# A decoder layer on one core: fixed engine orders for 16 tiles in place of rounds, banks chosen tile by tile, two load queues, and a causal mask in quarter-array products

## The edit

The loop of rounds goes. Every engine has one function for each piece of work (`do_q1(n)`, `do_negmax(n)`, ...), and a written list of calls for all 16 tiles, different on each engine. The list runs self-attention of tiles 0 to 11 first, then mixes the cross-attention and feed-forward of earlier tiles with the rest. Each kind of result has a table of banks, one for each tile, and waits for a bank's last reader stand in TensorE's list where they are needed. The buffers for the scores, exponentials and feed-forward rows become two deep, those of x six and those of the context three. The weights of the attention are loaded on two queues (SyncE's and ScalarE's), in another order. The mask's four products of 128 x 128 by 256 columns become eight quarter products of 64 x 64 by 256 columns, two for each bank, at rows 0 or 64 and columns 0 and 64 of the array. TensorE's list has 40 more idle products at the start and 142 between the last tiles' products (`hold_clock`).

```diff
-XT_A, QK_1, V_1, PT_0, PT_1, PV_A, OT_A, Y_A = 7, 5, 6, 6, 5, 6, 5, 6
...
+XT_A = (1, 2, 0, 3, 0, 7, 3, 5, 4, 6, 4, 7, 3, 4, 0, 0)
+QK_1 = (1, 2, 0, 2, 0, 7, 7, 4, 4, 5, 4, 7, 3, 4, 0, 1)
...
-        xin, ctx_sb = ring("xin", [P, C], copies=4), ring("ctx_sb", [P, CC, P])
+        xin, ctx_sb = ring("xin", [P, C], copies=6), ring("ctx_sb", [P, CC, P], copies=3)
...
-        scA, probA = ring("scA", [P, PC, CC * P], copies=1), ring("probA", [P, PC, CC * P], copies=1)
+        scA, probA = ring("scA", [P, PC, CC * P]), ring("probA", [P, PC, CC * P])
...
-        def rounds(body):
-            for i in range(NT + 25):
-                body(i)
...
+            load_x(0)
+            load("wk1", w_sb["wk1"], wk1)
+            load_x(1)
+            load("wk2", w_sb["wk2"], wk2)
+            load("wo1", w_sb["wo1"], wo1)
+            load("wq2", w_sb["wq2"], wq2)
+            load_x(2)
+            load_x(3)
+            load("wgu", wgu_f, wgu)
+            load("wdn", wdn_f, wdn)
...
         @block.scalar
+            load("wq1", wq1)
+            load("wv1", wv1)
+            act.dma_start(ctx_sb(0)[:], ctxT[0]).then_inc(ctx_loaded[0], 16)
+            load("wv2", wv2)
...
             def masks(banks):
-                for k in banks:
-                    last = pe.matmul(bank(k, CC * P), identb[:], causal_q[:], start=True, stop=False,
-                                     skip_group_check=True)
+                for j, k in enumerate(banks):
+                    r = S * (j % 2)
+                    for b in range(NB):
+                        last = pe.matmul(bank(k, CC * P)[b * S:(b + 1) * S, :], identb[r:r + S, r:r + S],
+                                         causal_q[r:r + S, :], start=True, stop=False, skip_group_check=True,
+                                         tile_position=(r, b * S))
...
+            hold_clock(24, 7)
+            hold_clock(40, 7)
+            do_k2(0); do_xn_t_A(0); do_v2(0); do_q1(0); do_v1(0); do_k1(0); pe.wait_ge(sems["v2_b_ready"], 1)
...
+            pe.wait_ge(sems["sub1_done"], 5); do_mask(5); do_p_t_0(4); do_scores0(5); do_scores1(5)
+            pe.wait_ge(sems["x1_ready"], 4); do_p_t_1(4); pe.wait_ge(sems["pT0_ready"], 5); do_q1(7); do_pvA(4)
...
+            pe.wait_ge(sems["sub0_done"], 12); do_stB(0); pe.wait_ge(sems["onA_ready"], 10); do_p_t_1(11)
...
+            hold_clock(17, 6)
+            do_down(12)
+            hold_clock(41, 6)
+            do_xq_t(14); do_up0(14); do_up1(14); do_xq_t(15)
+            hold_clock(26, 6)
+            pe.wait_ge(sems["h0_done"], 15); do_up0(15); pe.wait_ge(sems["h1_done"], 15); do_up1(15); do_h_t(13)
+            hold_clock(17, 6)
+            do_down(13)
+            hold_clock(11, 6)
+            pe.wait_ge(sems["h1_done"], 16); do_h_t(14)
+            hold_clock(15, 7)
+            do_down(14); do_h_t(15)
+            hold_clock(15, 7)
+            do_down(15)
```

More of the change, by code:

```diff
@@ L39, with score_set @@
 E_HI, E_LO = float(np.exp(CLIP * SCALE)), float(np.exp(-CLIP * SCALE))
-XT_A, QK_1, V_1, PT_0, PT_1, PV_A, OT_A, Y_A = 7, 5, 6, 6, 5, 6, 5, 6
[L43 to L48, removed]
+def score_set(first, step):
+    return tuple(first + step * k for k in range(PC))
+XT_A = (1, 2, 0, 3, 0, 7, 3, 5, 4, 6, 4, 7, 3, 4, 0, 0)
+QK_1 = (1, 2, 0, 2, 0, 7, 7, 4, 4, 5, 4, 7, 3, 4, 0, 1)
+V_1 = (3, 3, 3, 1, 2, 7, 7, 7, 7, 4, 7, 5, 2, 6, 4, 7)
+SC_A = tuple(score_set(*k) for k in ((4, 1), (4, 1), (3, 1), (3, 1), (0, 1), (0, 1), (0, 1), (0, 1), (0, 1), (0, 1), (0, 1), (0, 1), (0, 1), (0, 1), (1, 1), (3, 1)))
+PT_0 = (1, 0, 2, 3, 4, 7, 5, 7, 6, 6, 5, 5, 6, 0, 7, 2)
+PT_1 = (3, 7, 1, 4, 5, 5, 7, 5, 4, 4, 4, 6, 4, 5, 2, 0)
+PV_A = (1, 7, 1, 4, 5, 5, 4, 7, 5, 6, 0, 4, 7, 7, 0, 6)
+OT_A = (1, 7, 1, 4, 6, 6, 5, 5, 6, 4, 2, 7, 2, 5, 2, 0)
+Y_A = (1, 7, 1, 5, 5, 4, 6, 4, 6, 6, 7, 1, 7, 5, 2, 0)
+XT_B = (5, 5, 7, 6, 7, 4, 7, 0, 5, 5, 4, 7, 4, 3, 6, 7)
+Q_2 = (4, 5, 7, 4, 4, 1, 5, 1, 6, 4, 0, 0, 7, 3, 5, 4)
+K_2 = (0, 0, 4, 5, 6, 7, 2, 2, 2, 4, 4, 7, 2, 2, 1, 6)
+V_2 = (2, 3, 4, 7, 6, 0, 5, 0, 2, 5, 5, 2, 4, 1, 7, 7)
+SC_B = tuple(score_set(*k) for k in ((0, 1), (0, 1), (0, 1), (0, 1), (2, 1), (2, 1), (0, 1), (0, 1), (0, 1), (2, 1), (0, 1), (1, 1), (0, 1), (0, 1), (1, 1), (1, 1)))
+PV_B = (4, 5, 7, 1, 2, 7, 4, 4, 5, 2, 4, 5, 6, 4, 0, 1)
+OT_B = (6, 6, 6, 1, 2, 2, 4, 7, 4, 5, 0, 5, 5, 0, 0, 1)
+Y_B = (5, 6, 4, 6, 0, 2, 4, 4, 0, 5, 0, 1, 4, 4, 0, 1)
+XQT = (0, 6, 6, 7, 7, 3, 5, 3, 1, 5, 6, 0, 0, 5, 1, 5)
+UP_0 = ((1, 0), (4, 5), (6, 7), (5, 6), (7, 4), (7, 5), (7, 1), (5, 0), (5, 7), (4, 7), (4, 7), (0, 7), (0, 6), (5, 0), (1, 7), (1, 7))
+UP_1 = ((6, 2), (5, 7), (1, 3), (3, 4), (0, 1), (0, 1), (6, 1), (4, 6), (1, 2), (5, 1), (0, 1), (1, 2), (7, 5), (1, 7), (2, 0), (0, 2))
+H_T = (7, 1, 6, 7, 5, 0, 6, 0, 5, 6, 5, 5, 2, 5, 0, 5)
+DOWN = (7, 0, 1, 7, 7, 6, 5, 3, 5, 7, 5, 5, 2, 5, 0, 5)
+W_SUM = 2
+BV_T = 1
+BV_Y = 0
 def decoder_layer(nc, xs, ctxT, mask, wq1, wk1, wv1, wo1, wq2, wk2, wv2, wo2, vectors, wgu, wdn,
@@ L157, in decoder_layer @@
         sems = {n: sem(n) for n in names}
-        x_loaded = [sem(f"x_loaded_{k}") for k in range(4)]
-        ctx_loaded = [sem(f"ctx_loaded_{k}") for k in range(2)]
+        x_loaded = [sem(f"x_loaded_{k}") for k in range(6)]
+        ctx_loaded = [sem(f"ctx_loaded_{k}") for k in range(3)]
         out_stored = [sem(f"out_stored_{k}") for k in range(2)]
[L162 to L168, removed]
@@ L182, in _, with load @@
         def _(sp):
[L183 to L190, removed]
+            def load(n, dst, src):
@@ L191, in _, with load_x @@
                 sp.dma_start(dst[:], src).then_inc(s_w[n], 16)
-            for n in (2, 3):
+            def load_x(n):
                 sp.dma_start(xin(n)[:], xs[n]).then_inc(x_loaded[n], 16)
[L194 to L208, removed]
@@ L301, in _, with do_vepsA, do_rstdA, do_vepsB @@
-            rounds(body)
+            def do_vepsA(n):
+                pool.wait_ge(sems["mvA"], n + 1)
+                pool.tensor_scalar(vepsA(n)[:], mvA(n)[:, 1:2], EPS, None, ALU.add)\
+                    .then_inc(sems["vepsA"], 1)
+            def do_rstdA(n):
+                pool.wait_ge(sems["vepsA"], n + 1)
+                pool.tensor_tensor(rstdA(n)[:], vepsA(n)[:], nhalf[:], ALU.pow)\
+                    .then_inc(sems["rstdA"], 1)
+            def do_vepsB(n):
+                pool.wait_ge(sems["mvB"], n + 1)
+                pool.tensor_scalar(vepsB(n)[:], mvB(n)[:, 1:2], EPS, None, ALU.add)\
+                    .then_inc(sems["vepsB"], 1)
@@ new lines, in do_rstdB, with do_x1b @@
+            def do_rstdB(n):
+                pool.wait_ge(sems["vepsB"], n + 1)
+                pool.tensor_tensor(rstdB(n)[:], vepsB(n)[:], nhalf[:], ALU.pow)\
+                    .then_inc(sems["rstdB"], 1)
+            def do_x1b(n):
+                pool.wait_ge(sems["x1_ready"], n + 1)
+                if n >= 2:
+                    pool.wait_ge(sems["x2_ready"], n - 1)
+                pool.tensor_tensor(x1b(n)[:], x1(n)[:], beta_sb, ALU.add)\
+                    .then_inc(sems["x1b_ready"], 1)
@@ new lines, in do_clip, with do_vepsD, do_rstdD @@
+            def do_clip(n):
+                pool.wait_ge(sems["expB_done"], n + 1)
+                pool.tensor_scalar(probB(n)[:], expB(n)[:], hi_all[:, n:n + 1], E_LO, ALU.min, ALU.max)\
+                    .then_inc(sems["clip_done"], 1)
+            def do_vepsD(n):
+                pool.wait_ge(sems["mvD"], n + 1)
+                pool.tensor_scalar(vepsD(n)[:], mvD(n)[:, 1:2], EPS, None, ALU.add)\
+                    .then_inc(sems["vepsD"], 1)
+            def do_rstdD(n):
+                pool.wait_ge(sems["vepsD"], n + 1)
+                pool.tensor_tensor(rstdD(n)[:], vepsD(n)[:], nhalf[:], ALU.pow)\
+                    .then_inc(sems["rstdD"], 1)
@@ new lines, in do_vepsC, with do_rstdC @@
+            def do_vepsC(n):
+                pool.wait_ge(sems["mvC"], n + 1)
+                pool.tensor_scalar(vepsC(n)[:], mvC(n)[:, 1:2], EPS, None, ALU.add)\
+                    .then_inc(sems["vepsC"], 1)
+            def do_rstdC(n):
+                pool.wait_ge(sems["vepsC"], n + 1)
+                pool.tensor_tensor(rstdC(n)[:], vepsC(n)[:], nhalf[:], ALU.pow)\
+                    .then_inc(sems["rstdC"], 1)
+            mask_and_first_ones()
+            do_vepsA(0); do_rstdA(0)
@@ L661, in _, with do_xn_t_A, do_q1, do_k1 @@
-            rounds(body)
+            def do_xn_t_A(n):
+                pe.wait_ge(sems["xnA_ready"], n + 1)
+                transposes(bank(XT_A[n]), xnA(n), CC, ident)\
+                    .then_inc(sems["xn_t_A"], 1)
+            def do_q1(n):
+                if n == 0:
+                    pe.wait_ge(s_w["wq1"], 16)
+                pe.wait_ge(sems["xnT_A_ready"], n + 1)
+                project_t(bank(QK_1[n])[:, 0:C], xnTA(n), w_sb["wq1"])
+            def do_k1(n):
+                if n == 0:
+                    pe.wait_ge(s_w["wk1"], 16)
+                project_t(bank(QK_1[n])[:, C:2 * C], xnTA(n), w_sb["wk1"])\
```

(217 more changed lines are left out.)

1144 lines of the change are left out of this document (589 added, 555 removed).

## What the kernel has to compute

```python
x = x + attn(layernorm(x), Wq, Wk, Wv, Wo)                      # causal, softmax
x = x + xattn(layernorm(x), ctx, mask, Wq, bq, ..., ln_gamma, ln_beta, residual_scale)
x = x + ffn(layernorm(x), w_gate_up, w_down)

def attn(x, Wq, Wk, Wv, Wo):
    ...
    att = jnp.einsum('bhqd,bhkd->bhqk', q, k) / jnp.sqrt(D)
    att = softmax(jnp.where(causal, att, -jnp.inf))
    return jnp.einsum('bhqk,bhkd->bhqd', att, v)... @ Wo.T

def xattn(h, ctx, mask, ...):
    scores = clip(where(mask, clip(q @ k.T / scale, -50, 50), -1e4), -50, 50)
    delta = clip(residual_scale, 0, 0.3) * (softmax(scores) @ v @ Wo.T + bo)
    return layernorm(delta) * ln_gamma + ln_beta

def ffn(x, w_gate_up, w_down):                                  # bitlinear: quantised weights, rounded rows
    a, b = split(bitlinear(x, w_gate_up), 2)
    return bitlinear(silu(a) * b, w_down)
```

## Where the time went without the edit

| | before |
|---|---|
| median of 3 runs | 326.51 us |
| the profiled execution, its own time | 326.56 us |
| its span in the trace | 324.8 us |
| TensorE products, busy | 281.0 us (87%) |
| VectorE, busy | 258.1 us (79%) |
| ScalarE, busy | 213.2 us (66%) |
| GpSimd, busy | 93.2 us (29%) |
| HBM read, written | 9.97 MB, 2.10 MB |

### One profiled run, no edit

The page is one execution under the profiler, slowest core; times in us unless marked ns, Lnnn a source line. Parts: engine busy times, 40 slices in busy tenths (PEclk is TensorE's granted clock), DMA queues, the critical chain, the costliest instruction groups (busy, mean ns, idle before and its releaser), DMA issues.

```text
span 324.8 us, 8782 instructions
## 1 busy us (share of the span) xinstructions
PE 281.0 (87%) x3570; PEld 224.7 (69%) x3586; DVE 258.1 (79%) x696; ACT 213.2 (66%) x469; POOL 93.2 (29%) x187
## 2 busy tenths in 40 slices
PE   3738989899999999999999999999999999966333
PEld 3626778687878787869696969687877878744212
DVE  3243999998989898989898989898988979767560
ACT  1232577777787869595959595968787777753212
POOL 7100054232424242424141414142322323232200
PEclk9975899999999999999999999999999999998575
DMA  8930000001010101010101010101001010000000
GB/s 273 420 118 0 16 20 19 18 18 34 16 37 16 34 18 35 16 35 18 34 18 34 19 34 7 42 6 35 18 5 33 0 35 3 18 1 18 0 16 16
DMA packets 8680, 12.63 MB, mean 39 GB/s; under 512 B 1088, under 2 KB 7232, under 8 KB 8384
## 3 DMA queue, kind: packets, MB, share of 16 engines
q1 hardware_dynamic: 8352, 11.54, 10.3%
q10 hardware_dynamic: 288, 0.54, 0.5%
HBM read 9.97 MB, written 2.10 MB: 37 GB/s over the span
## 4 chain that ended last, share of the span: by engine, by line
PE 46%; ACT 37%; DVE 7%; DMA 4%; issue 2%; SPq 2%; POOL 1%; POOLq 0%; ACTq 0%; DVEq 0%
PE psum L449 15%; PE psum L455 10%; PE psum L461 10%; PE psum L491 5%; ACT expB L427 5%; PE psum L483 4%; ACT hT L379 4%; DMA xin<-in_xs 4%; ACT th L419 3%; ACT kbd L362 2%; ACT qbd L389 2%; PE psum L466 2%; ACT probA L413 2%; ACT xnTB L374 2%; ACT kbd L364 2%
## 5 line engine op out<-in xcount | busy, mean ns | idle before, releaser
L260 POOL TENSOR_SCALAR probB<-expB,hi_all 128x1024 f32<-128x1024 f32 x16 | 17.9, 1121 | 106.9 <-ACT expB L427 106.9
L499 PE MATMUL psum<-wgu_q,xqT 128*128 128x512 bf16 x112 | 30.0, 387 | 3.0 <-DVE scA L869 1.0
L362 ACT ACTIVATE kbd<-psum,head 128x256 f32<-128x256 f32 x16 | 7.6, 474 | 30.7 <-PE psum L455 30.7
L330 ACT ACTIVATE oTB<-psum 128x256 f32<-128x256 f32 x16 | 6.1, 384 | 27.5 <-PE psum L461 27.5
L353 ACT ACTIVATE hr<-hh,codedc,hsc 128x1024 f32<-128x1024 f32 x16 | 19.9, 1242 | 5.5 <-DVE hsc L769 5.4
L461 PE MATMUL psum<-ident,probA 128*128 128x128 f32 x128 | 17.6, 283 | 5.8 <-ACT probA L413 5.5
L499 PEld LDWEIGHTS psum<-wgu_q,xqT 128*128 128x128 bf16 x128 | 10.5, 99 | 14.3 <-issue 3.7
L903 DVE SCALAR_TENSOR_TENSOR hh<-th,psum 128x512 f32<-128x512 f32 x16 | 11.0, 688 | 11.1 <-ACT th L419 11.1
L455 PEld LDWEIGHTS psum<-xnTA,wq 128*128 128x128 f32 x128 | 18.4, 209 | 1.8 <-issue 0.9
L461 PEld LDWEIGHTS psum<-ident,probA 128*128 128x128 f32 x128 | 15.1, 146 | 6.6 <-ACT probA L413 5.8
L455 PE MATMUL psum<-xnTB,wq 128*128 128x128 f32 x128 | 18.5, 288 | 1.3 <-ACT xnTB L374 0.8
(11 more groups left out here) (153 smaller groups left out, 825.9 us busy)
## 6 DMA issues: line engine op xcount, KB each, us to landing
xin<-in_xs SPq DMA_DIRECT2D x16, 128.0 KB, 2.1
ctx_sb<-in_ctxT SPq DMA_DIRECT2D x16, 128.0 KB, 2.3
wgu_f<-in_wgu SPq DMA_DIRECT2D x1, 2048.0 KB, 10.0
out<-fin SPq DMA_DIRECT2D x16, 128.0 KB, 1.7
wdn_f<-in_wdn SPq DMA_DIRECT2D x1, 1024.0 KB, 12.1
vectors_sb<-in_vectors ACTq DMA_DIRECT2D x1, 514.5 KB, 3.9
wq<-in_wq SPq DMA_DIRECT2D x2, 256.0 KB, 8.2
wk<-in_wk SPq DMA_DIRECT2D x2, 256.0 KB, 8.7
```

The costliest lines, as they stand in the source:

```text
L260: pool.tensor_scalar(probB(n)[:], expB(n)[:], hi_all[:, n:n + 1], E_LO, ALU.min, ALU.max)\
L362: act.activation(kbd(n)[:, :, :, 1, :], bank(QK_1)[:, C:2 * C].rearrange("p (c b k) -> p c b k", c=CC, b=NB), ACT.Copy, scale=head[:, 1:2])
L499: last = pe.matmul(bank(k), x[:, c, :], wgu_q[:, c, f0:f0 + HALF], start=(c == 0), stop=(c == CC - 1))
```

## A guess before measuring

The prediction took TensorE to bound the middle, with the gains at the two ends: 326.5 - 9 (start) - 11 (end) - 3.5 (mask) + 2 (new stalls) = 305 us, range 294 to 319.

## Timing with the edit

The edit saved 5.2% of the run time.

The changed kernel took 309.96 us (median of 4 runs, 307.53 to 311.87) against 326.89 us before: ratio 0.9477, 95% interval 0.9399 to 0.9555, so 4.5 to 6% faster. Measured again beside its variants it took 307.84 us against 327.55 us (0.9432, 0.9363 to 0.9501). The profiled execution took 307.53 us, with a span of 305.7 us.

What follows compares the result with a forecast made beforehand.

Steps and rivals of the forecast that it cites:

- The start: First 60 us: of TensorE's 17.5 idle us, 9 us are taken back by earlier x tiles and causal attention run ahead.
- The 12.18 us: At the start: the wait for a tile of x standing behind the weights in one queue, put at 12.18 us.
- The second reason: At the start: causal attention of a dozen tiles runs ahead, so VectorE's quantising no longer holds TensorE; within the 9 us.
- The end: From 280 us: feed-forward work left for the drain and clock-holding idle products take back 11 of TensorE's 21.1 idle us.
- The mask: Each tile's four mask products, 0.44 us: quarter products side by side save half, 16 x 0.22 = 3.5 us.
- The middle: From 60 to 280 us: fixed orders and closely shared banks add 2 us of new stalls.
- The feared way to the other side: Middle: VectorE-heavy phases and fixed orders raise idle time from 5 to over 30 us, giving 330 us; slower 0.09.

## Review

### Why the prediction was right

The forecast was 305 us in a range of 294 to 319; the kernel took 309.96 us, and 307.84 us when measured again, against 327 us before.

**Main cause.** The fixed orders, with the banks and buffers that belong to them, put other tiles' products under waits of TensorE that the rounds left open. With the new order, banks, buffers and queues, but the mask in whole-array products, no new idle products, and the third and fourth tiles of x loaded behind the feed-forward weights as before, the kernel took 313.45 us against 327.3 us: 13.9 us, about 70% of the 19.7 us that the whole change gave (307.84 against 327.55 us, on another chip). In its trace TensorE is busy 280.5 us, as before the change (281.0), and idle 29.1 us in place of 43.8. Before, it waited once each 6.1, 5.5, 4.9 and 3.9 us at the two ends; with the new order no wait is longer than 3.1 us. The order was not run without the bank tables, the deeper buffers or the weights' split over two queues; their share in the 13.9 us is open.

**The start: 9 us expected, 8.7 us of idle time found, mostly for the second of two reasons.** The prediction's two reasons were that the late tile of x comes sooner, and that the causal attention of many tiles covers the weights' preparation. The first held only in small part. VectorE waits for x as before, 7.8 us at the longest, for the fifth tile in place of the third. The 12.18 us that the prediction took as a wait was the transfer's time from issue to landing. With the two tiles of x loaded early in the old order the kernel took 323.17 us against 327.55 (4.4 us, interval 0.15 to 1.7% of the time), and in the new order the same move is worth 1.7 us, inside the scatter. The second reason held: with the tiles of x late, the new order alone brought TensorE's idle time in the first 60 us from 17.47 to 8.74 us.

**The end: 11 us expected, 6 to 8 found, by the clock as well as by the order.** The order alone cut TensorE's idle time behind the middle from 21.1 us (after 280 us) to 16.8 (after 260 us), 4.3 us. The 142 idle products are worth 2 to 4 us: 4.0 by the medians (311.87 us without them, 307.84 with them), and 3.9, 3.8 and 1.8 us between the same product and the end in three traces without them. They are not work saved: they keep the granted clock at 1.00, where without them it fell to 0.54 and eight gate and up products took 3.60 us, against 1.90 us for eight in the changed kernel; in the trace with 3.9 us it was also at 0.50 in the last 7.3 us. The Trainium skill, "TensorE: Matmul & The Clock Gate" (Part 1), says that the clock is gated at the lower level by default and that activity releases it; the trace agrees: 0.54 after a stretch in which TensorE was busy 1.44 of 5 us, and 1.00 through the end with the idle products.

**The mask: 3.5 us expected, nothing measurable found.** This term was mis-sized: the prediction took half of a mask's 0.44 us. Eight quarter products take 0.34 us where four whole ones take 0.43, and the whole-array products on either side take back what is gained: with a product ahead and one behind, 2.36 us with quarter masks and 2.26 with whole ones. With whole-array masks the kernel took 308.55 us against 307.84, inside the scatter. The new order also parts the causal scores of 12 tiles in two halves with another product between, and 0.62 to 0.72 us become 0.81; that price was not in the forecast. The Trainium skill, "TensorEngine Tiling (Array Packing)" (Key Properties), says that different tiles of the array can load and multiply in parallel, and that a change of the tiling mode drains the array. The trace agrees with the first, by an estimate: one whole product comes every 0.43 / 4 = 0.11 us, so eight of the same 256 columns one after another would take 0.86 us, not 0.34. The second fits the time that the neighbours lose and the parted scores, but no run here isolates it.

**The middle: 2 us of new stalls feared, none found.** TensorE is idle 3.3 us from 60 to 260 us, and was idle 5.2 us from 60 to 280: a gain of 1.9 us. With 8.7 at the start, 4.3 for the order at the end and 2 to 4 for the idle products the found terms come to 17 to 19 us, where the prediction's came to 21.5 and the two comparisons gave 16.9 and 19.7. That the sum came so near is in part luck: the mask and the end fell short by 6 to 8 us together, and the middle gained 1.9 us where 2 were to be lost. The feared way to the other side, phases in which VectorE holds TensorE, shows faintly: VectorE is busy 19.47 of 20 us from 240 to 260 us, and TensorE's share falls there to 19.00 us, the lowest of the middle.

```profile
240.00:260.00 20.00, 19.00 (x237) 14.85 (x239) 19.47 (x69) 16.05 (x32) 7.17 (x13) 1.00 0.08 22
```

The columns of this window of the changed kernel are the window, its length, busy us (count) of TensorE, its weight loads, VectorE, ScalarE and GpSimd, the granted clock, the DMA share and GB/s.

### What to carry to other kernels

Where one engine is full in the middle, count its idle time at the two ends and ask what other tiles' work could stand there; an order that covers a wait gives back as much as a shorter wait, and what a faster load removes may come back as the next wait. A transfer's row in the chain is its time to landing; what the engine waited is in the waits. Idle products pay where the real ones behind them would run at the lower clock and lie on the last chain. A saving inside a product group has to be read from the product ahead of it to the one behind, since the neighbours can lose what the group gains.

### What the runs showed that was not expected

**One program, two times at the start.** Of the changed kernel's eight runs four took 307.5 to 307.9 us, three 310.9 to 311.9, and one 309.0. Two traces of it (span 305.7 us, the first fence, and 309.3 us, the second) show the granted clock fall at different times:

```profile
10.00:20.00 10.00, 8.11 (x77) 6.37 (x77) 2.74 (x12) 4.54 (x14) 1.55 (x4) 0.84 1.02 408
20.00:30.00 10.00, 7.88 (x86) 6.08 (x85) 7.99 (x13) 6.26 (x17) 1.58 (x4) 0.99 0.10 32
```

```profile
10.00:20.00 10.00, 7.83 (x81) 5.95 (x79) 2.74 (x12) 5.22 (x17) 1.56 (x4) 1.00 1.03 412
20.00:30.00 10.00, 6.71 (x56) 6.06 (x57) 7.51 (x13) 4.33 (x12) 1.58 (x4) 0.66 0.07 23
```

In the first the clock is low before 20 us. The products there take longer, but behind them TensorE waits in any case for a result of VectorE that stands behind the fifth tile of x, and this wait is then only 1.7 us long. In the second the clock is full before 20 us, TensorE waits 4.6 us for the same result (the tile is there at 22.0 us in the first and at 22.5 in the second), and the clock is low behind the wait, where nothing hides it. The first product of the value bias (`wo` by `bvT`) starts at 29.11 us in the first and at 31.16 in the second, which is 2.1 of the 3.6 us. The same gate and up product starts at 267.73 us in the first and at 271.30 us in the second, and the end is 38.0 us behind it in both. Where the remaining 1.5 us are lost, between these two products, stays open.

**VectorE's busy time fell by 16.5 us with the same 696 instructions.** Its timeline, of the kernel before and then of the changed one:

```profile
311.85 0.69 DVE L903 SCALAR_TENSOR_TENSOR hh<-th,psum 128x512 f32<-128x512 f32 x1 [1.67 <-ACT th L419]
312.57 0.69 DVE L913 TENSOR_TENSOR hh<-hh,psum 128x512 f32<-128x512 f32 x1
313.17 0.68 DVE L916 SCALAR_TENSOR_TENSOR hh<-th,psum 128x512 f32<-128x512 f32 x1
```

```profile
288.37 0.15 DVE L1185 TENSOR_SCALAR sx<-sx 128x1 f32<-128x1 f32 x1
288.44 0.15 DVE L1242 RECIPROCAL hsc<-hmax 128x1 f32<-128x1 f32 x1
```

An instruction that needs the one ahead of it starts 0.72 us behind its start (L913 after L903); one that doesn't, 0.60 us (L916 after L913). The changed order sets small pieces of several tiles side by side, and instructions of 0.15 us then start every 0.07 us. How much of the 19 us comes from this was not measured.
